# Banded attention weights transposed on TensorE, with the values laid out by DMA

**Trace summary.** How to read it: one execution, slowest core, us unless ns; L and a number is a source line. 1 busy time by engine, 2 the same in 40 slices (tenths; PEclk the granted TensorE clock), 3 DMA queues, 4 the chain that set the end, 5 groups by cost and what they waited for, 6 DMA issues and landing times.

```text
span 796.5 us, 14198 instructions; the slowest of 8 cores (790.0 to 796.5 us)
## 1 busy us (share of the span) xinstructions
PE 584.0 (73%) x4828; PEld 399.1 (50%) x4828; DVE 650.2 (82%) x1601; ACT 533.4 (67%) x1060; POOL 324.9 (41%) x258
## 2 busy tenths in 40 slices
PE   5756777778877967966868768867877786678656
PEld 3333545545654744643734635745665454446345
DVE  2489998998899899895346797999899989999962
ACT  1236876796778769664565568668767967877671
POOL 6156434634553464450001452464355346434600
PEclk9979999899789799897878888898888999999965
DMA  9201030030120120110210210210310401100000
GB/s 268 94 1 54 2 104 32 9 126 1 53 81 1 57 78 2 53 54 0 82 53 1 81 54 1 68 68 2 86 49 1 134 1 53 29 1 1 1 5 4
DMA packets 6120, 36.77 MB, mean 46 GB/s; under 512 B 672, under 2 KB 928, under 8 KB 2592
## 3 DMA queue, kind: packets, MB, share of 16 engines
q1 hardware_dynamic: 6048, 35.86, 14.2%
HBM read 35.73 MB, written 0.13 MB: 45 GB/s over the span
## 4 chain that ended last, share of the span: by engine, by line
DVE 43%; PE 33%; issue 17%; ACT 5%; DMA 1%; POOL 0%; DVEq 0%; SPq 0%; ACTq 0%; POOLq 0%
DVE rn_t L916 8%; PE sc L450 6%; DVE rn_g L913 5%; DVE rot L934 4%; PE mm L498 4%; DVE rstd L843 3%; DVE ssq L891 3%; PE mm L523 3%; PE mm L512 3%; DVE sums L964 3%; DVE rn L920 2%; PE pj L402 2%; DVE nvt L840 2%; PE pv L512 2%; PE sc L477 2%
## 5 line engine op out<-in xcount | busy, mean ns | idle before, releaser
L1187 POOL TENSOR_TENSOR cosp<-raw,tabs 128x512 f32<-128x512 f32 x96 | 138.6, 1452 | 308.3 <-ACT raw L650 308.3
L1203 POOL TENSOR_TENSOR rot<-rot,rn 128x512 f32<-128x512 f32 x96 | 99.5, 1046 | 70.6 <-DVE rn L920 37.7
L402 PE MATMUL pj<-attn_w,x_in 128*128 128x512 f32 x192 | 103.0, 662 | 23.4 <-issue 14.6
L1195 POOL TENSOR_TENSOR rot<-rot,cosp 128x512 f32<-128x512 f32 x48 | 74.1, 1543 | 48.9 <-DVE rot L934 48.9
L680 ACT ACTIVATE qT<-tp 128x512 f32<-128x512 f32 x52 | 31.1, 598 | 92.7 <-PE tp L425 92.7
L701 ACT ACTIVATE dense<-prT 32x256 f32<-32x256 f32 x208 | 85.7, 412 | 7.4 <-DVE prT L992 5.2
L916 DVE TENSOR_TENSOR rn_t<-rn_g,rn 128x16 f32<-128x16 f32 x144 | 82.6, 574 | 2.5
L425 PE MATMUL tp<-early_sb,rot 128*128 128x128 f32 x416 | 69.8, 298 | 18.4 <-POOL rot L1203 18.3
L412 PE MATMUL pj<-attn_w,x_in 128*128 128x512 f32 x96 | 55.1, 657 | 36.6 <-ACT sq L661 36.6
L498 PE MATMUL mm<-oT,attn_w 128*128 128x128 f32 x416 | 78.9, 367 | 3.7 <-ACT oT L722 3.7
L498 PEld LDWEIGHTS mm<-oT,attn_w 128*128 128x128 f32 x416 | 73.0, 272 | 8.0 <-ACT oT L722 5.9
(11 more groups left out here) (139 smaller groups left out, 1150.6 us busy)
## 6 DMA issues: line engine op xcount, KB each, us to landing
attn_w<-attn_w SPq DMA_DIRECT2D x26, 1024.0 KB, 4.9
ffn_w<-ffn_w SPq DMA_DIRECT2D x12, 533.0 KB, 4.2
late_sb<-late SPq DMA_DIRECT2D x1, 1547.5 KB, 9.3
early_sb<-early SPq DMA_DIRECT2D x1, 321.0 KB, 3.2
out<-out_sb SPq DMA_DIRECT2D x2, 64.0 KB, 1.7
```

The lines of the kernel that those rows point to most:

```text
L402: pe.matmul(pj[j % 2][:, :], x, w_qk(layer)[:, j * 512:(j + 1) * 512], start=True, stop=True).then_inc(pj_filled, 1)
L1187: pool.tensor_tensor(by_head(cosp[:, cols]), by_head(raw[:, cols]), tab.unsqueeze(1).to_broadcast([128, HALF, DH]), ALU.mult).then_inc(cos ...
L1195: pool.tensor_tensor(rot[:, cols], rot[:, cols], cosp[:, cols], ALU.add).then_inc(added[j], 1)
L1203: pool.tensor_tensor(q, q, rn[:, j * HALF:(j + 1) * HALF].unsqueeze(2).to_broadcast([128, HALF, DH]), ALU.mult).then_inc(rot_done, 1)
```

**Starting point.**

| what | before |
|---|---|
| median of 3 runs (lowest to highest) | 797.83 us (797.51 to 798.71) |
| the profiled execution: its own time, span of its slowest core | 798.33 us, 796.5 us |
| busy: TensorE matmul, weight load | 584.0 us (73%), 399.1 us |
| busy: VectorE, ScalarE, GpSimd | 650.2 us (82%), 533.4 us (67%), 324.9 us (41%) |
| granted TensorE clock, mean of the core | 0.881 |
| chain that ended last: VectorE, TensorE, issue, ScalarE | 43%, 33%, 17%, 5% |
| one step, from one `rstd L798` in the chain (591.35 us) to the next (619.00 us) | 27.65 us |
| `prT<-pr L992`, VectorE transposes | 52 of 0.706 us, 36.7 us |
| `rs<-sums L978`, VectorE reciprocal of 8 columns | 52 of 0.199 us, 10.3 us |
| `dense<-prT L714`, ScalarE copies | 156 of 0.414 us, 64.5 us |
| transposes `tp<-early_sb,rot L425` in the chain | 0.65 us for 4 |

**Task.**

```python
def attn_layer(x, Wqkv, qs, ksc, Wo):
    q, k, v = split_heads(x @ Wqkv)                    # 16 heads of 64
    q, k = l2norm(q) * qs, l2norm(k) * ksc
    q = q * cos * scale + rotate_half(q) * sin * scale
    k = k * cos / scale + rotate_half(k) * sin / scale
    # local_attention: windows of 32 queries, 64 keys (window before, own window)
    sim = einsum('bhwie,bhwje->bhwij', bq, bk2) * 8.0
    attn = softmax(where(mask, -max, sim), -1)
    out = einsum('bhwij,bhwje->bhwie', attn, bv2)
    return out.reshape(b, n, 1024) @ Wo

for i in range(6):
    x = attn_layer(shift_tokens(x), ...) + x
    x = ffn_layer(shift_tokens(x), ...) + x            # layernorm, W1, a * gelu(gate), W2
```

**Modification.**

- TensorE transposes the weights (8 transposes of 128x128 a unit, into the banks of the scores), and ScalarE copies each half to `prT` once. `dense`, `cross`, VectorE's transposes and ScalarE's block copies go.
- The columns of the value weights are reordered so that even and odd heads stand apart. After ScalarE has drained them, 14 DMAs a unit copy the values to `v_ctx`, which holds for every window the 64 rows that it sees (own window and the one before) on partitions 0-63 for even heads and 64-127 for odd heads; two more a pair of tiles carry the last window of the first tile to the second.
- TensorE multiplies window by window: 64 products of 64x64 by 64x32 a unit.
- The reciprocal root is taken once a unit for all 32 head columns, with its temporaries in the first `tp` bank in PSUM (3 rounds of 3 instructions after the guess).
- The weight loads are issued from a list that interleaves them with the DMAs of the values, and the orders of all five lists change.

```diff
+            def spread_v(n, e):
+                t, src = n % TILES, v[:, e, :]
+                sp.wait_ge(pj_drained, PJ * n + 5 + e)
+                if e == 0:
+                    wait(sp, pv_filled, 2 * (n - 1))
+                own, before = slice(DH * e + WIN, DH * (e + 1)), slice(DH * e, DH * e + WIN)
+                for w in range(WINS):
+                    r = slice(w * WIN, (w + 1) * WIN)
+                    sp.dma_start(v_ctx[own, t, w, :], src[r]).then_inc(v_spread[n % 2], 16)
+                    if w + 1 < WINS:
+                        sp.dma_start(v_ctx[before, t, w + 1, :], src[r]).then_inc(v_spread[n % 2], 16)
+            def cross_v(n):
+                wait(sp, pv_filled, 2 * n)
+                for e in range(2):
+                    sp.dma_start(v_ctx[DH * e:DH * e + WIN, 1, 0, :], v[128 - WIN:128, e, :]).then_inc(v_crossed, 16)
...
+            def transpose_weights(m, b):                       # TensorE
+                pe.wait_ge(p_normed[b], m + 1)
+                for i in range(4):
+                    c = (4 * b + i) * 128
+                    last = pe.transpose(sc[b][:, i * 128:(i + 1) * 128], pr[:, c:c + 128], ident)
+                last.then_inc(prT_filled, 1)
             def values(m, b):
-                for h in heads:
-                    o, hv = at(h)
-                    last = pe.matmul(o, vl[:, t, hv], dense[:, h, :], start=(h - heads[0] < 2), stop=(t == 0),
-                                     skip_group_check=True)
...
+                pe.wait_ge(v_spread[m % 2], 16 * 2 * (2 * WINS - 1) * (m // 2 + 1))
+                pe.wait_ge(prT_set, 2 * m + b + 1)
...
+                for c in range(4 * b, 4 * b + 4):
+                    for w in range(WINS):
+                        for e in range(2):
+                            r, at = slice(DH * e, DH * (e + 1)), c % 4 * 128 + w * WIN
+                            last = pe.matmul(to[r, at:at + WIN], v_ctx[r, t, w, c * DH:(c + 1) * DH],
+                                             prT[r, c, w * WIN:(w + 1) * WIN], start=True, stop=True,
+                                             skip_group_check=True)
                 last.then_inc(pv_filled, 1)
...
-            def place_own(m, b):                               # ScalarE
-                for w in range(WINS):
-                    r = slice(w * WIN, (w + 1) * WIN)
-                    last = act.activation(dense[r, hs, r], prT[r, hs, WIN:CTX], ACT.Copy)
...
+            def take_weights(m, b):                            # ScalarE
+                act.wait_ge(prT_filled, 2 * m + b + 1)
+                act.activation(prT[:, 4 * b:4 * b + 4, :], sc[b][:, :].rearrange("p (c t) -> p c t", c=4),
+                               ACT.Copy).then_inc(prT_set, 1)
...
+            def qk_root_guess(n):                              # VectorE
+                dve.wait_ge(summed, 4 * r + 4)
+                wait(dve, tp_drained, TP * n - 1)
+                dve.tensor_scalar(root_sum, ssq[:, :], 1e-24, None, ALU.max).then_inc(rn_guess, 1)
...
+                guess(root_sum, rn[:, :]).then_inc(rn_guess, 1)
+            def qk_root(n, i):
+                dve.tensor_tensor(root_g, root_sum, rn[:, :], ALU.mult).then_inc(rn_steps, 1)
+                dve.wait_ge(rn_steps, at + 1)
+                dve.tensor_tensor(root_t, root_g, rn[:, :], ALU.mult).then_inc(rn_steps, 1)
+                dve.wait_ge(rn_steps, at + 2)
+                dve.scalar_tensor_tensor(out=rn[:, :], in0=root_t, scalar=ROUND_LESS[i], in1=rn[:, :],
+                                         op0=ALU.subtract, op1=ALU.mult).then_inc(rn_steps, 1)
...
             for step in STEPS:                                 # TensorE, from the projections on
                 project_qk(step - 1, 0)
                 project_qk(step - 1, 1)
+                transpose_weights(step - 2, 0)
                 project_qk(step - 1, 2)
                 project_qk(step - 1, 3)
-                project_v(step - 1, 0)
+                transpose_weights(step - 2, 1)
                 values(step - 2, 0)
                 values(step - 2, 1)
                 out_proj(step - 2, 0)
                 out_proj(step - 2, 1)
                 transpose_qk(step - 1, 0)
+                project_v(step - 1, 0)
...
             for step in STEPS:                                 # VectorE, around the attention sum
+                normalise(step - 2, 1)
+                sum_squares(step - 1, 2)
+                sum_squares(step - 1, 3)
+                turn_sin(step - 1, 2)
+                qk_root_guess(step - 1)
+                qk_root(step - 1, 0)
+                turn_add(step - 1, 1)
+                qk_root(step - 1, 1)
+                qk_root(step - 1, 2)
+                turn_sin(step - 1, 3)
                 add_attention(step - 2)
-                turn_sin(step - 1, 3)
                 turn_add(step - 1, 3)
...
             for step in STEPS:                                 # GpSimd
+                turn_cos(step - 3, 2)
+                turn_add(step - 3, 0)
+                turn_add(step - 3, 2)
+                turn_norm(step - 3, 0)
                 turn_cos(step - 3, 3)
-                turn_norm(step - 3, 0)
                 turn_norm(step - 3, 1)
                 turn_norm(step - 3, 2)
                 turn_norm(step - 3, 3)
                 turn_cos(step - 2, 0)
                 turn_cos(step - 2, 1)
-                turn_cos(step - 2, 2)
-                turn_add(step - 2, 0)
-                turn_add(step - 2, 2)
```

More of the change, by code:

```diff
@@ L188, in build @@
         ssq = sb("ssq", [128, 2 * H])
-        rn_g = sb("rn_g", [128, 2 * H])
-        rn_t = sb("rn_t", [128, 2 * H])
         rn = sb("rn", [128, 2 * H])
@@ L197, in build @@
         kT = sb("kT", [128, HP, 2, T])
-        v = sb("v", [128, 2, TILES, INNER])
+        v = sb("v", [128, 2, INNER // 2])
+        v_ctx = sb("v_ctx", [128, TILES, WINS, INNER // 2])
         mx = sb("mx", [128, H])
@@ L202, in build @@
         rs = sb("rs", [128, H])
-        prT = sb("prT", [128, H, CTX])
-        dense = sb("dense", [128, H, 128])
-        cross = sb("cross", [128, H, WIN])
+        prT = sb("prT", [128, HP, 128])
         oT = sb("oT", [128, HP, 128])
@@ L214, in build @@
         csq = sb("csq", [128, 128])
-        nvt = sb("nvt", [128, 1])
         rstd = sb("rstd", [128, 1])
@@ L249, in build @@
         mm_y, mm_gates = mm[:, 384:512], mm[:, 0:H]
-        pv_var, pv_spread = pv[:, 0:1], pv[:, 128:256]
+        pv_var, nvt, pv_spread = pv[:, 0:1], pv[:, 1:2], pv[:, 128:256]
+        root_sum, root_g, root_t = (tp[0][:, i * 2 * H:(i + 1) * 2 * H] for i in range(3))
         mm_both, pv_vars, pv_spreads = mm[:, 0:T], pv[:, 0:TILES], pv[:, 128:128 + T]
@@ L269, in build @@
         p_normed = [sem(f"p_normed{b}") for b in range(2)]
-        prT_set, placed = sem("prT_set"), sem("placed")
+        prT_filled, prT_set = sem("prT_filled"), sem("prT_set")
+        v_spread, v_crossed = [sem("v_spread0"), sem("v_spread1")], sem("v_crossed")
         pv_filled, pv_drained = sem("pv_filled"), sem("pv_drained")
@@ L323, in _, with load_qk @@
         def _(sp):
-            def load_attn(layer):
-                use = 16 * (layer // 2)
+            def load_qk(layer):
                 wait(sp, pj_filled, PJ * TILES * (layer - 1) - 2)
@@ L329, in load_attn, with load_vo @@
                              ).then_inc(qk_in[layer % 2], 16)
+            def load_vo(layer):
                 wait(sp, wo_done, TILES * (layer - 1))
@@ L336, in load_ffn @@
                 sp.dma_start(ffn_w[k % 2][:, :], ffn_dram[k % LAYERS]).then_inc(ffn_in[k % 2], 16)
+            def spread_v(n, e):
[13 more added lines that the diff above has]
+                    sp.dma_start(v_ctx[DH * e:DH * e + WIN, 1, 0, :], v[128 - WIN:128, e, :]).then_inc(v_crossed, 16)
             sp.dma_start(early[:, :], early_dram).then_inc(early_in, 16)
             sp.dma_start(late[:, :], late_dram).then_inc(late_in, 16)
[L340 to L343, removed]
+            for layer in range(2):
+                load_qk(layer)
+                load_vo(layer)
+                load_ffn(layer)
+            sp.wait_ge(zeroed, 4)
+            for n in ALL_UNITS:
+                layer, t = n // TILES, n % TILES
+                spread_v(n, 0)
+                spread_v(n, 1)
+                if t == 0:
+                    cross_v(n)
+                    if 2 <= layer + 1 < A_LAYERS:
+                        load_vo(layer + 1)
+                        if layer + 1 != B_LAYER:
+                            load_ffn(layer + 1 if layer + 1 < B_LAYER else layer)
+                elif 2 <= layer + 2 < A_LAYERS:
+                    load_qk(layer + 2)
             for t in range(TILES):
@@ L432, in scores_mask @@
                 wait(pe, sc_taken[b], n)
-                wait(pe, pv_drained, 2 * n if b else 0)
+                wait(pe, pv_drained if b else prT_set, 2 * n if b else 2 * n - 1)
```

(102 more changed lines are left out.)

24 lines of the change are left out of this document (removed).

**After the run.** The edit cost 8.9% of the run time.

The kernel became slower: 869.11 us (median of 4 runs, 869.04 to 869.38) against 797.67 us, a ratio of 1.089 (95% interval 1.088 to 1.091). The forecast was 700 us.

The account below looks back on a forecast made before the run. A chain shared by TensorE, ScalarE and VectorE was taken as the bound. Savings of 4.4, 1.1 and 0.70 us, together 6.2 a step, shrink to 3.75; times 26 that is 98 us, giving 700 us, range 655 to 750.

Parts of the forecast that it names:

- 64 products cost 2.0 us: Multiplying weights and values on TensorE: 64 small products a unit cost about 2.0 us, priced from 1.01 us for 32.
- The gap of 1.76 us in front of the second half goes: TensorE between the two bursts of products: no wait for ScalarE's placings; with cheaper products, 4.4 us off a step.
- The placings in ScalarE's chain go: ScalarE's part of the chain: about 1.7 us of placings become one copy of 0.6 us, 1.1 us off a step.
- One sine product leaves the place behind the attention sum: VectorE behind the attention sum: one sine product of 0.70 us leaves that place in the chain.
- TensorE has 22.5 us of work a unit: TensorE: busy 584 us, eight transposes add about 1.2 us a unit; 22.5 us work, near 24 us with unavoidable waits.
- The root becomes cheap: VectorE's reciprocal root for all 32 heads becomes cheap; with the transpose gone, VectorE loses some 7 us a unit.
- A tie with GpSimd and the root: GpSimd may scale rows only after the root of all 32 heads; part of the 6.2 us a step comes back.
- The rival, copies of the values that land too late: Layout by DMA: seven queued copies land 5 us after the weights are ready, about 830 us; chance of slower 0.08.
- no gap: Between the two bursts of products on TensorE: the 1.76 us wait vanishes, since one copy per half replaces the placings.

**Why the prediction was wrong.**

**The main cause.** The changed kernel takes 869.1 us instead of 797.7 us because its new order of VectorE's list puts the normalising of the second half of the weights behind four operations for the next unit (two sine products, two sums of squares), while the weights are now transposed on TensorE, which can't go on without them. With the normalising and the reciprocal that it needs moved ahead of them, and nothing else changed, the kernel took 742.7 us, 7% less than the kernel before. The loss of 126.4 us comes in two parts, which the traces show. The transposes waited 98.6 us for the normalising, and 10.2 us when it came early. And the wait lets TensorE's clock fall: in the step looked at it was granted 1.00 until 626, 0.97 until 628, and 0.50 from there to 641, through the products (7.0 us) and the output projection (3.7 us). With the same late normalising, but with useless products put into the wait, the kernel took 784.6 us, so the clock was worth at least 84.5 us (it still fell in 11 of the 26 units there). The length of the wait is itself not order alone: two sine products and the normalising took 2.6 us longer in that step than the 0.69 us that each takes when GpSimd stands still, and no run separates this from the order. The Trainium skill, page "TensorE: Matmul & The Clock Gate", section "Part 1: The HAM clock gate (the "warmup" mystery)", says of this that "the default state is throttled, and activity releases the throttle"; the traces agree that the clock falls behind idle time, down to two levels only, 0.50 and 1.00, and comes back while TensorE works. In that step it came back behind 11.8 us of unbroken work; with the products issued twice it stood at 0.50 for some 16 us of it.

**The sum of the forecast, term by term.**

- *64 products cost 2.0 us, since 32 of the scores' took 1.01 us.* Wrong by a factor of two even at full clock. The row counted 32 records, and an fp32 product leaves two of them: the scores issue 16 products for it. At full clock the 64 products took 2.05 us a half, the two overlapping a little, 3.9 us from the first to the output projection, hence 1.9 us more than forecast; at half clock they took 7.0 us. Issuing them twice cost 173.8 us in the changed kernel, where they are all on the path. The old products and their rows from the window before, 94.7 us in all, at whatever clock they had, were cheaper than the new ones with the normalising early (119.4 us).
- *The gap of 1.76 us in front of the second half goes, since one copy per half replaces the placings, and the stretch up to the output projection gets 4.4 us shorter.* The gap went, 45.0 us in the kernel before. But a longer one came, 3.88 us in most steps and 98.6 us in all, in front of the transposes, and the stretch took 7.0 us instead of 6.4. The forecast took the placings' wait away and never asked what the transposes wait for in their turn.
- *The placings in ScalarE's chain go, 1.1 us.* They went (ScalarE is busy 398.7 us instead of 533.4), yet ScalarE was no longer in that stretch of the chain: VectorE was.
- *One sine product leaves the place behind the attention sum, 0.7 us.* It did, but the first half of the value projection came into the same stretch, and from the output projection's end to the spread (the product that copies the norm's root to all partitions) it took 5.3 us instead of 4.2. That projection was not the cause: put back ahead of the transposes (with the normalising early) it made the kernel 6.7 us slower, 749.4 us.
- *TensorE has 22.5 us of work a unit with the eight transposes, and stands near 24 us.* The sum left out what it named: 584 us over 26 units is 22.5 us before the transposes are added. Measured were 690.5 us, 26.6 a unit, in the changed kernel, much of it at half clock, and 600.1 us, 23.1 a unit, with the normalising early.
- *The root becomes cheap, and VectorE loses some 7 us of work a unit.* The first half is right: its products took 0.20 us each, from 0.57 and 1.00 us, though each covers twice the columns. VectorE's busy time fell by only 118.7 us, 4.6 us a unit. Part of what the root lost came back at the sine products, mean 1,072 ns from 768, and at the normalising, 1,158 ns from 687. In the step looked at, two sine products and the normalising took 1.17, 1.73 and 1.74 us, as they began while GpSimd was multiplying cosines (the sine products) or adding (the normalising); the same operations took 0.69 us when GpSimd stood still as they began. The last two each ended 0.54 us after GpSimd's operation did (627.63 after 627.09, 629.29 after 628.75). With the normalising early in the list it took 757 ns in the mean, as less of GpSimd's work fell on it. The Trainium skill, page "SBUF — State Buffer", section "Who interferes with whom", states that "A DVE instruction with two SBUF inputs contends with a GpSimd instruction that reads SBUF"; the trace agrees, by the times just given. Both operations have two SBUF inputs, and so have those of the root before, while the new ones read one from PSUM.
- *A tie with GpSimd and the root would give back 2.4 us a step.* This was seen, but only behind the main cause. With the normalising early the step is 24.7 us (the forecast said 23.9), and its chain goes through the root, GpSimd and the q/k transposes. Over all units the mean step fell by 2.1 us (28.37 to 26.24), where the forecast had 3.75. So the forecast of 700 us was also missed by the mended kernel, by 43 us. The dearer products do not explain that: in the steps of 24.7 us they are off the chain, and with the value projection early too, products, output projection and the wait for the copies cost TensorE 48 us less and the time did not fall. What the traces show instead is the root and GpSimd as the limit of these steps, and, within the stacks, steps of 25.7 to 28.0 us where the clock fell against 24.0 to 25.4 elsewhere; what each is worth stays open.
- *The rival, copies of the values that land too late, 830 us.* Right that the kernel could get slower, wrong on the cause. A copy of 64 KB took 2.0 us to land, but the copies follow each other at about 0.6 us and not at 2.0 us, and TensorE waited 0.6 us for them in the whole changed kernel. With the normalising early it waited 26.3 us for them.

The step that failed the forecast is "no gap" in front of the new products: the wait for the weights was put at nothing, because ScalarE's placings were gone, and the products behind it were priced at full clock and at half their records. The forecast did not follow the new list of VectorE from the exponentials to the weights that TensorE was going to wait for. The runs showed 3.88 us of waiting a step there (98.6 us in all) and the fall of the clock behind it (at least 84.5 us), where 4.4 us a step were to be saved.

**What to carry to other kernels.**

When work moves to TensorE, ask what its first instruction waits for, and read the feeding engine's list up to that point: each instruction ahead of it is on the path. A wait of TensorE costs more than its length where it lets the granted clock fall, so compare the clock of the stretch behind it (here products of 3.9 us took 7.0); a filler of useless products in the wait is a cheap way to price the two apart, if it starts while the clock is still 1.00. And divide a row's record count by the calls in the code before you take a price from it.

**What the runs showed of the hardware.**

- TensorE's clock fell to 0.50 while the engine stood idle for 3.88 us, and stayed there through the 7.0 us of small products and the 3.7 us of the output projection behind that (with the products issued twice: some 16 us at 0.50). The same products ran at 1.00 in the two units of the same kernel that had no such wait, in 17 of 26 units with the normalising early, and in 25 of 26 with the value projection early too. Behind waits of 1.0 to 2.2 us the clock sometimes fell and sometimes did not; what decides that is not shown.
- Products in fp32 of 64 by 64 weights with 32 columns, two records each, took 2.05 us for 64 records at a granted clock of 1.00, 32 ns each, and 3.41 us at 0.50, 53 ns each. The scores' products, with 32 columns of weights and 128 moving, took 1.01 us for 32 records, 32 ns each, at 1.00. At this size the two shapes cost the same a record.
- VectorE's two-input operations on SBUF of 128x512 elements took 0.69 us when GpSimd stood still as they began, and up to 1.76 us when it was at work; three of these ended 0.54 to 0.56 us after GpSimd's operation ended.
- 390 copies of 64 KB, 25.6 MB in all, raised the DMA queue's share from 14.2% to 25.0% and cost TensorE 0.6 us of waiting while it was late itself.
